# One list of jobs for the recurrent part, the second stream one job behind the first

### Which function is being tuned?

```python
h = relu(einsum('ts,bsh->bth', adj, x @ Wg0 + bg0))
h = relu(einsum('ts,bsh->bth', adj, h @ Wg1 + bg1))
for p in range(1, 5):                       # widths 1, 2, 3, 4
    nw = Tv // p                            # Tv = 256 nodes
    wins = h[:, :nw * p, :].reshape(Bv * nw, p, Hd)
    last = lstm_last(Wih[p - 1], Whh[p - 1], bih[p - 1], bhh[p - 1], wins)   # p steps, state zero at first
    h = h.at[:, arange(nw) * p + (p - 1), :].set(last.reshape(Bv, nw, Hd))
# one step: i, f, g, o = split(x_t @ Wih.T + h @ Whh.T + bias)
#           c = sigmoid(f) * c + sigmoid(i) * tanh(g);  h = sigmoid(o) * tanh(c)
x = layernorm(x + h)
```

### What was edited?

The jobs of both streams are put in one list: job 0 of stream 0, then job k of stream 0 followed by job k - 1 of stream 1, and last job 10 of stream 1. All three engines go through this list, and the counts that the semaphores are compared with are taken from it. The instructions of a job are as before. The diff, with the bodies of the loops cut where only their indentation differs:

```diff
+        ORDER = [(0, 0)]
+        for k in range(1, NJ):
+            ORDER += [(k, 0), (k - 1, 1)]
+        ORDER += [(NJ - 1, 1)]
+        LATER = [2 if step else 0 for _, step, _, _, _ in JOBS]
+
+        def before(k, s):
+            return [j for j, _ in ORDER[:ORDER.index((k, s))]]
+
         def jobs_before(i, k, s):
-            return i * 2 * NJ + 2 * k + s
+            return i * 2 * NJ + len(before(k, s))
 
         def acts_before(i, k, s):
-            return i * 2 * NG + 2 * sum(GATES[:k]) + s * GATES[k]
+            return i * 2 * NG + sum(GATES[j] for j in before(k, s))
 
         def prods_before(i, k, s):
-            later = [2 if step else 0 for _, step, _, _, _ in JOBS]
-            return i * 2 * sum(later) + 2 * sum(later[:k]) + s * later[k]
+            return i * 2 * sum(LATER) + sum(LATER[j] for j in before(k, s))
...
 # ScalarE (act)
-                for k, (wd, step, _, _, shape) in enumerate(JOBS):
-                    for s in range(2):
-                        if k == 1:
-                            act.wait_ge(hid_ready, jobs_before(i, 0, s) + 1)
+                for k, s in ORDER:
+                    wd, step, _, _, shape = JOBS[k]
+                    if k == 1:
+                        act.wait_ge(hid_ready, jobs_before(i, 0, s) + 1)
...
 # TensorE (pe)
-                for k, (wd, step, seq, _, shape) in enumerate(JOBS):
-                    for s in range(2):
+                for k, s in ORDER:
+                    wd, step, seq, _, shape = JOBS[k]
                     if k == 0:
                         pe.wait_ge(h2_saved, (i * 2 + s + 1) * T)
                     else:
                         pe.wait_ge(act_done, acts_before(i, k - 1, s) + GATES[k - 1])
 
                     if k >= 2 and step == 0:
                         pe.wait_ge(hid_ready, jobs_before(i, k - 1, s) + 1)
                     if k >= FIRST_TAKEN:
                         pe.wait_ge(taken_ready[s], taken_before(i, s, k) + 1)
                         gate_products(k, s, 0, shaped(taken[s][step], shape), True, step == 0)
                     else:
                         gate_products(k, s, 0, seq(hc[s]), True, step == 0)
                     if step > 0:
                         pe.wait_ge(hid_ready, jobs_before(i, k - 1, s) + 1)
                         gate_products(k, s, 1, shaped(hid[s], shape), False, True)
...
 # VectorE (dve)
-                for k, (wd, step, seq, kept, shape) in enumerate(JOBS):
-                    for s in range(2):
+                for k, s in ORDER:
+                    wd, step, seq, kept, shape = JOBS[k]
...
```

More of the change, by code:

```diff
@@ new lines, in _ @@
+                for k, s in ORDER:
+                    wd, step, _, _, shape = JOBS[k]
+                    if k == 1:
+                        act.wait_ge(hid_ready, jobs_before(i, 0, s) + 1)
+                    n = acts_before(i, k, s)
+                    for g_, fn in ((0, ACT.Sigmoid), (2, ACT.Tanh), (1, ACT.Sigmoid), (3, ACT.Sigmoid)):
+                        if g_ == 1 and step == 0:
+                            continue
+                        n = n + 1
+                        act.wait_ge(gates_ready, n)
+                        nc.scalar.activation(shaped(gates[s][:, g_, :], shape),
+                                             shaped(banks[4 * s + g_][:, :], shape), fn,
+                                             bias=bias[:, 4 * (wd - 1) + g_:4 * (wd - 1) + g_ + 1]
+                                             ).then_inc(act_done, 1)
+                    act.wait_ge(cell_ready, jobs_before(i, k, s) + 1)
+                    nc.scalar.activation(shaped(tcell[s], shape), shaped(cell[s], shape),
+                                         ACT.Tanh).then_inc(tanh_ready, 1)
@@ L1091, in _ @@
                                          start=True, stop=True).then_inc(h2_ready, 1)
-                for k, (wd, step, seq, _, shape) in enumerate(JOBS):
-                    for s in range(2):
[L1094 to L1108, removed]
+                for k, s in ORDER:
+                    wd, step, seq, _, shape = JOBS[k]
+                    if k == 0:
+                        pe.wait_ge(h2_saved, (i * 2 + s + 1) * T)
+                    else:
+                        pe.wait_ge(act_done, acts_before(i, k - 1, s) + GATES[k - 1])
+                    if k >= 2 and step == 0:
+                        pe.wait_ge(hid_ready, jobs_before(i, k - 1, s) + 1)
+                    if k >= FIRST_TAKEN:
+                        pe.wait_ge(taken_ready[s], taken_before(i, s, k) + 1)
+                        gate_products(k, s, 0, shaped(taken[s][step], shape), True, step == 0)
+                    else:
+                        gate_products(k, s, 0, seq(hc[s]), True, step == 0)
+                    if step > 0:
+                        pe.wait_ge(hid_ready, jobs_before(i, k - 1, s) + 1)
+                        gate_products(k, s, 1, shaped(hid[s], shape), False, True)
                 for s in range(2):
@@ new lines, in _ @@
+                for k, s in ORDER:
+                    wd, step, seq, kept, shape = JOBS[k]
+                    g_ = [shaped(gates[s][:, m, :], shape) for m in range(4)]
+                    cl, pr = shaped(cell[s], shape), shaped(prod[s], shape)
+                    acts = acts_before(i, k, s)
+                    dve.wait_ge(act_done, acts + 2)
+                    if step == 0:
+                        V.tensor_tensor(cl, g_[0], g_[2], ALU.mult).then_inc(cell_ready, 1)
+                    else:
+                        V.tensor_tensor(pr, g_[0], g_[2], ALU.mult).then_inc(prod_ready, 1)
+                        dve.wait_ge(act_done, acts + 3)
+                        V.tensor_tensor(cl, cl, g_[1], ALU.mult).then_inc(prod_ready, 1)
+                        dve.wait_ge(prod_ready, prods_before(i, k, s) + 2)
+                        V.tensor_tensor(cl, cl, pr, ALU.add).then_inc(cell_ready, 1)
+                    dve.wait_ge(act_done, acts + GATES[k])
+                    dve.wait_ge(tanh_ready, jobs_before(i, k, s) + 1)
+                    V.tensor_tensor(seq(hc[s]) if kept else shaped(hid[s], shape), g_[3],
+                                    shaped(tcell[s], shape), ALU.mult).then_inc(hid_ready, 1)
+                    if kept and 2 <= wd < 4:
+                        dve.wait_ge(hid_ready, jobs_before(i, k, s) + 1)
+                        for nwd, nstep, nseq, _, nshape in JOBS[k + 1:k + 2 + wd]:
+                            V.tensor_copy(shaped(taken[s][nstep], nshape), nseq(hc[s])).then_inc(taken_ready[s], 1)
```

### What does the profiler show before the change?

One profiled execution on the slowest core, in us unless ns is written; L12 is line 12 of the kernel. 1 busy time (PEld: TensorE's weight loads), 2 busy tenths in 40 slices (PEclk: granted clock), 3 DMA queues, 4 the chain that ended last, 5 costly groups with the idle time before them and its releaser, 6 DMA issues.

```text
span 2013.0 us, 27163 instructions
## 1 busy us (share of the span) xinstructions
PE 1382.6 (69%) x5344; PEld 1073.0 (53%) x5344; DVE 1537.4 (76%) x9536; ACT 745.0 (37%) x2122; POOL 193.2 (10%) x855
## 2 busy tenths in 40 slices
PE   4777877877877767767772234215576899999994
PEld 3666666666666656666661033104354566675753
DVE  5887887887887888888788999999755655555555
ACT  2333333333333333333332233225111466556565
POOL 2111111111111111111112000000000000000000
PEclk7555555555555555555555565658788999999997
DMA  5000000000000000000000000000000000000003
GB/s 140 1 1 1 1 1 1 1 1 1 1 1 1 1 1 1 1 1 1 1 1 1 0 0 1 0 0 1 0 0 0 0 1 0 0 0 0 0 0 83
DMA packets 13209, 12.60 MB, mean 6 GB/s; under 512 B 624, under 2 KB 10000, under 8 KB 13072
## 3 DMA queue, kind: packets, MB, share of 16 engines
q1 hardware_dynamic: 13072, 11.23, 2.0%
HBM read 7.03 MB, written 4.19 MB: 6 GB/s over the span
## 4 chain that ended last, share of the span: by engine, by line
DVE 55%; PE 35%; issue 6%; ACT 3%; DVEq 1%; POOL 0%; ACTq 0%; POOLq 0%
PE bank L1054 14%; PE bank L848 8%; DVE rowD L1421 4%; DVE wk L1258 3%; PE bank L807 3%; DVE AE L1287 3%; PE bank L1064 3%; DVE sc L1277 2%; DVE q L1435 2%; DVE xst L1215 2%; DVE sc L1184 2%; DVE sc L1241 2%; DVE sc L1304 2%; PE bank L1037 2%; DVE H_row L1189 2%
## 5 line engine op out<-in xcount | busy, mean ns | idle before, releaser
L807 PE MATMUL bank<-ident,AE 128*128 128x128 f32 x383 | 148.4, 457 | 209.6 <-DVE AE L1287 200.7
L858 PE MATMUL bank<-AE,yc 128*128 128x2 f32 x764 | 203.7, 359 | 29.5 <-DVE yc L1215 13.4
L602 ACT ACTIVATE v_raw<-I_tile,AE,NB 128x1 f32<-128x1 f32 x382 | 133.7, 381 | 237.4 <-DVE NB L1191 237.4
L858 PEld LDWEIGHTS bank<-AE,yc 128*128 128x128 f32 x764 | 181.8, 318 | 64.1 <-DVE yc L1215 44.0
L848 PEld LDWEIGHTS bank<-AE 128*128 128x128 f32 x764 | 182.6, 320 | 58.9 <-DVE AE L1325 58.9
L595 ACT ACTIVATE sc<-sc 128x1 f32<-128x1 f32 x254 | 51.5, 203 | 432.1 <-DVE sc L1241 432.1
L848 PE MATMUL bank<-AE 128*128 128x2 f32 (+31 forms) x764 | 198.9, 382 | 8.6
L807 PEld LDWEIGHTS bank<-ident,AE 128*128 128x128 f32 x383 | 60.2, 198 | 231.2 <-DVE AE L1287 222.2
L941 PE MATMUL bank<-dx,pair_bf 128*128 128x448 bf16 (+1 forms) x54 | 26.8, 497 | 218.7 <-DVE dx L1387 218.7
L1201 DVE CUSTOM_DVE_ANT_0 xst<-AE,bank 128x256 f32<-128x256 f32 (+7 forms) x382 | 115.0, 326 | 55.5 <-PE bank L807 52.1
L862 PE MATMUL bank<-yc,I_tile 128*128 128x1 f32 x508 | 146.2, 357 | 12.6
(11 more groups left out here) (493 smaller groups left out, 3239.7 us busy)
## 6 DMA issues: line engine op xcount, KB each, us to landing
out_dram<-xs SPq DMA_DIRECT2D x16, 256.0 KB, 3.2
adj_sb<-in_adj_dram SPq DMA_DIRECT2D x1, 256.0 KB, 2.9
b_bc<-in_L_gnn_b_dram SPq DMA_DIRECT2D x2, 64.0 KB, 2.8
W1s<-in_L_gnn_W_dram SPq DMA_DIRECT2D x1, 64.0 KB, 2.4
W2s<-in_L_gnn_W_dram SPq DMA_DIRECT2D x1, 64.0 KB, 2.5
Wg0s<-in_L_gnn_Wg_dram SPq DMA_DIRECT2D x1, 64.0 KB, 2.3
Wg1s<-in_L_gnn_Wg_dram SPq DMA_DIRECT2D x1, 64.0 KB, 2.1
bg_bc<-in_L_gnn_bg_dram SPq DMA_DIRECT2D x1, 64.0 KB, 3.6
```

The source lines that it names most:

```text
L602: ins = nc.scalar.activation(v_raw[odd][:, t:t + 1], I_[:, t, lead:lead + 1], ACT.Identity, bias=AE[:, t, here_a(j):here_a(j) + 1], scale=nb)
L807: ins = nc.tensor.transpose(banks[j % 2][:, t * P:(t + 1) * P], AE[:, t, here_a(j):here_a(j) + 1].to_broadcast([P, P]), ident[:])
L858: ins = nc.tensor.matmul(banks[odd][:, N:N + 2], yc[odd][:, 0, t:t + 1].to_broadcast([P, P]), AE[:, t, place:place + 2], start=(t == t0), ...
```

### How long did it take before?

| what | value |
|---|---|
| median of three runs | 2012.62 us (2011.33 to 2013.33) |
| profiled execution, its own time | 2014.71 us |
| profiled execution, span of the trace | 2013.0 us |
| busy, share of the span: TensorE, VectorE, ScalarE | 69%, 76%, 37% |
| granted TensorE clock over the span, of full speed | 0.649 |
| granted clock, 1600 to 1750 us | 1.00 |
| TensorE busy, 1700 to 1750 us | 47.53 of 50 us |
| VectorE and ScalarE busy there | 25.60 and 32.24 us |
| share of L1054 (gate products) on the chain that ended last | 14% |

### Faster or slower?

Run time stayed within half a per cent, down by 0.19%.

The changed kernel takes 2007.99 us (median of 18 runs, 2006.28 to 2009.28); the kernel before, run beside it, 2011.71 us (18 runs). The ratio is 0.9981, 95% interval 0.9974 to 0.9988: 3.7 us off.

A forecast was written before the change was run, and what follows sets the result against it. TensorE was taken to bound the recurrent part; -3.11 + 0.8 + 0.95 + 0.75 = -0.6 us a pair, taken as -0.75, 3 us over four pairs, gave 2009.6 us, range 2007.0 to 2012.8.

The forecast's parts named there:

- border waits of before: TensorE idle ahead of widths 3 and 4, 1.56 and 1.55 us, 3.11 us in each pair of chunks, to be covered.
- border wait that stays: Stream 0 entering width 3: six instructions, 2.65 us, cover part of a 3.44 us wait, so 0.8 us stays.
- stop at the start: Job 1 of stream 0 follows job 0 and needs its banks free from ScalarE: about 0.95 us new idle.
- stop at the end: Two jobs of stream 1 touch; TensorE waits for ScalarE's fourth gate: about 0.75 us new idle.
- The other three borders: Stream 1 at width 3 (4.6 us or more in front) and width 4 (3.45 us against 3.01 us): nothing stays.
- The rival: Lone start holds up ScalarE through short jobs, job 1's late hidden state is awaited: 1.5 us more a pair; chance 0.10.

### Why was the prediction right, and one term too small?

The main cause, shown: TensorE bounds the recurrent part, and the lag moves its stops. It covers most of the wait where widths 3 and 4 begin (the two borders) and pays for it with a new stop at each end of the lag; the recurrent part of a round, from its first gate product to the transposes behind it, went from 78.48 to 77.53 us. With the lag kept from both borders (ended before width 3) a round took 80.86 us, with one border covered 79.39 us, with both 77.53 us. The measured gain is 3.7 us (ratio 0.9981, interval 0.9974 to 0.9988); four rounds of 0.95 us are 3.8 us.

The forecast was 2009.6 us, 2007.0 to 2012.8, with a chance of 0.57 for "the same" and 0.33 for "faster". The time came to 2007.99 us, inside the range and 0.19% below the kernel before. Of the 1.6 us between forecast and time 0.9 us is the kernel before, which the forecast took at 2012.62 us and which ran in 2011.71 us beside the changed one; the gain itself was forecast at 3.0 us and came to 3.7 us. Term by term, in us a round, all from starts of TensorE's instructions:

| term | forecast | measured |
|---|---|---|
| border waits of before | -3.11 | -3.57 |
| border wait that stays (stream 0, width 3) | +0.8 | +0.75 |
| stop at the start | +0.95 | +1.04 |
| stop at the end | +0.75 | +0.82 |
| sum | -0.6, taken as -0.75 | -0.96; the round shows -0.95 |

- The border waits were the mis-sized term. The forecast took them from the idle column (1.56 and 1.55 us) and added only a guess of 0.15 us. Before, from the start of stream 0's six products of width 3 to the start of the next ones it was 3.44 us, against 1.72 us for the six of stream 1 that run undisturbed in the changed kernel (1731.16 to 1732.88): 1.72 us lost. At width 4 it was 3.01 us against 1.30 us: 1.71 us. The first products behind each of these two stops took another 0.07 us. Together 3.57 us.
- Why the idle column is short: the listed duration of a TensorE group runs past the start of the next one (1.88 us listed for products that hold the engine 1.72 us), so an idle that begins at the listed end begins late. The Trainium skill says the same (Perfetto Trace Analysis, section Tensor Engine Instruction (MATMUL, LD_WEIGHTS)): the profiler estimates the end of a TensorE instruction and does not observe it. This trace agrees in that listed ends and next starts overlap, by 0.16 us at each of the two stops.
- The border that stays was sized right. Only a three-gate job lies between the end of stream 0's width 2 and its width 3; the start of that job and the start of the width-3 products are 1717.74 - 1714.39 = 3.35 us apart. The six products need 2.70 us, which they took (1713.82 to 1716.52) in a copy of the changed kernel where the first products of widths 3 and 4 read a constant matrix and wait for nothing: 0.65 us, and 0.10 us more in the products behind it. That copy's recurrent part was 0.76 us a round shorter. The other three borders run without a stop, as forecast.
- The waits at the two ends were sized right too; what the forecast left out is the 0.10 us that the first products behind a stop take longer. At the start there are 3.62 us between the starts of the first and second job. Before, the six products of the first job took 1696.93 - 1694.25 = 2.68 us, as this row of the same timeline, from the seventh product on, shows:

```profile
1696.93 16.89 PE L1054 MATMUL bank<-G,WihT 128*128 128x512 f32 x38
```

  So the stop is 0.94 us, and 0.10 us behind it. At the end it is 2.45 us for 1.73 us of products, 0.72 us, and 0.10 us behind it. In both ScalarE has to finish the gates of the same stream before the banks are free.
- The rival, that ScalarE's late start with job 1 is felt later on (1.5 us more a round, about 2015.6 us), did not come. This is the changed kernel's timeline of TensorE, ScalarE and VectorE there:

```profile
1696.83 8.55 PE L1063 MATMUL bank<-G,WihT 128*128 128x512 f32 x19 [0.78 <-ACT dx L756]
...
1698.14 1.40 ACT L756 ACTIVATE dx<-bank,bias 128x512 f32<-128x512 f32 x2 [0.84 <-DVE G L1854]
...
1700.96 0.69 DVE L1854 TENSOR_TENSOR G<-dx 128x512 f32<-128x512 f32 x1 [0.69 <-ACT dx L761]
```

ScalarE does lose 0.84 us, but job 1's hidden state is ready at 1700.96 + 0.69 = 1701.65, and job 2 of stream 0, which needs it, begins twelve products of 0.44 us behind 1696.83, at about 1702.1. The margin is only some 0.4 us.

### What carries over to other kernels?

Shifting one of two interleaved streams by a job covers a dependent wait with whichever job lies across it, so count the borders it covers against the two places where one stream follows itself. Here two covered borders (2.82 us a round) beat two ends (1.86 us); one (1.04 us) did not. Size TensorE's stops by the distance between starts, less what the same products take where nothing interrupts them; the idle column alone was 0.16 us short a stop.

### What did the runs show of the hardware?

TensorE's granted clock can fall at the change from one round to the next, and in which round differs between the profiled executions. The windows of the kernel before and of the changed one, 8.8 us from about the start of the third round (stretch, its length, busy time and count of TensorE, weight load, VectorE, ScalarE and GpSimd, granted clock, DMA share, GB/s):

```profile
1776.90:1785.70 8.80, 8.78 (x33) 7.45 (x34) 6.57 (x39) 2.80 (x5) 0.00 (x0) 0.81 0.00 0
```

```profile
1774.90:1783.70 8.80, 8.77 (x48) 7.94 (x49) 7.24 (x40) 3.41 (x6) 0.00 (x0) 1.00 0.00 0
```

The first sixteen products of the round, on TensorE's timeline of the kernel before in its third and fourth rounds:

```profile
1776.92 5.41 PE L1064 MATMUL bank<-adjT,xst 128*128 128x256 f32 x16 [0.79 <-ACT xst L725]
...
1882.28 3.72 PE L1064 MATMUL bank<-adjT,xst 128*128 128x256 f32 x16 [0.78 <-ACT xst L725]
```

Ahead of both TensorE had made its transposes and stood idle 1.27 to 1.28 us and 0.78 to 0.79 us. Behind these same waits the products took 5.41 us in one round and 3.72 us in the next, 1.69 us apart. The 0.81 is the mean of a stretch that has both levels, 1.2 and 2.4 GHz, in it; two pieces of it show them, the clock in the third column from the end:

```profile
1778.00:1780.00 2.00, 2.00 (x7) 1.55 (x6) 1.85 (x12) 0.00 (x0) 0.00 (x0) 0.50 0.00 0
1781.00:1784.00 3.00, 3.00 (x16) 2.64 (x15) 2.72 (x18) 0.60 (x1) 0.00 (x0) 1.00 0.00 0
```

Of the profiled executions, those of the kernel before, of the one with the lag ended ahead of width 4 and of the two with the constant matrix show this once after their first round, those of the changed kernel and of the one with the lag ended ahead of width 3 not at all. With 3.8 us for the recurrent part it explains all but 0.2 us of the 5.7 us between the two profiled spans, so a single pair of profiles would have overstated the change by about half. How often the clock falls between rounds in the executions without a profile is not known. The Trainium skill (TensorE: Matmul & The Clock Gate, section Part 1: The HAM clock gate) gives these two levels as the clock's two states and says of the rise at a kernel's start that its point varies from run to run. The rows agree on the two levels; that the fall, too, comes now in one round and now in another they show by themselves.
